# Four heads' softmax maxima at once on disjoint row groups of TensorE, and projection units issued whole

### What is the reference?

```python
def attention(h, Wqkv, bqkv, Wproj, bproj):
    B, L, _ = h.shape
    qkv = (h @ Wqkv + bqkv).reshape(B, L, 3, H, HD)
    q, k, v = jnp.moveaxis(qkv, 2, 0)
    scale = HD ** (-0.5)
    attn = jnp.einsum('blhd,bmhd->bhlm', q, k) * scale
    attn = jax.nn.softmax(attn, axis=-1)
    out = jnp.einsum('bhlm,bmhd->blhd', attn, v).reshape(B, L, D)
    return out @ Wproj + bproj
...
h = layernorm(x, g1, be1)
h = h * (1.0 + scale_msa) + shift_msa
h = attention(h, Wqkv, bqkv, Wproj, bproj)
x = x + gate_msa * h
```

### Which lines change?

The maxima are now taken from the high parts of q and k alone. A step covers one block of 128 queries and one half of the keys for four heads: four matmuls of 32 rows each, on the four disjoint row groups of TensorE, each into its own bank, so that a step fills both `s_max` tiles. A step is made every second round, so there are 16 steps for a group of four heads. VectorE reduces a step in two instructions of two heads each, and between the two it takes the low part of a dense unit; the halves are joined by a small minimum after the 16th step. A step waits until both reductions of the step before are done. Before the first window 16 steps and a lead of 3 are made, where it was 8 steps and 3. Dense units are issued whole, at rounds 2, 4 and 6, and the row of maxima is made at round 4.

```diff
 DVE_PAIRS = (7,)
-SM_USES = GPB + 1
-
-SM_AHEAD = 3
-ROW_AT = 8 - SM_AHEAD
+GH = 4
+STEPS = 2 * GPB
+LEAD = 3
+ROW_AT = 4
...
     p32 = sb("p32", [P, RING, 2, TILE], F32)
     p_lo = [sb(f"p_lo{i}", [P, 2, TILE], F16) for i in range(RING)]
-    neg_max = sb("neg_max", [P, 2, GPB], BF16)
+    neg_half = sb("neg_half", [P, 2, GH, GPB, 2], BF16)
+    neg_max = sb("neg_max", [P, 2, GH, GPB], BF16)
...
-    STARTS = {1: (3,), 2: (3, 6), 3: (0, 3, 6)}
+    PLACES = {1: (2,), 2: (2, 6), 3: (2, 4, 6)}
...
             elif h in places:
-                for at, task in zip((0, 3) if h == H - 1 else STARTS[len(places[h])], places[h]):
-                    for part in range(2):
-                        mine[h, at + part] = (task, part, 2)
+                for at, task in zip(PLACES[len(places[h])], places[h]):
+                    mine[h, at] = task
                     if task[0] == "a" and late_units[task[1]][1] % 3 == 1 and late_units[task[1]][0] == "ada":
-                        mine[divmod(8 * h + at + 2, 8)] = (("c", late_units[task[1]][1] // 3), 0, 1)
+                        mine[h, at + 1] = ("c", late_units[task[1]][1] // 3)
...
-        return (n, i) if n < H or not last else None
+        return dense[b].get((h, r))
+
+    def max_step(b, h, r):
+
+        at = 8 * (H * b + h) + r
+        q = STEPS + LEAD + at // 2
+        return q if at % 2 and q < NB * KC * STEPS else None
...
-            def late_piece(d, part):
-                kind, u = late_units[d]
-                w = late_stage[d % 2]
-                if part == 0:
-                    pe.wait_ge(late_in[d % 2], 16 * (d // 2 + 1))
-                halves = range(2 * part, 2 * part + 2)
-                return batch_rows(bg[0:NB, :], w, bv4 if kind == "att" else sil, halves)
+            def late_piece(d):
+                pe.wait_ge(late_in[d % 2], 16 * (d // 2 + 1))
+                return batch_rows(bg[0:NB, :], late_stage[d % 2], bv4 if late_units[d][0] == "att" else sil, range(KC))
 
             def dense_piece(b, h, r):
-                task, part, parts = dense[b][h, r]
+                task = dense[b][h, r]
                 kind, n = task[0], bg_at[b, task]
                 out = bg
-                if part == 0 and n:
...
-                    if part == 0 and task[1] == 0:
+                    if task[1] == 0:
                         pe.wait_ge(bg_lo, sp_at[b, ("x", task[2], 3)] + 1)
-                    mm = cols_product(out[:], task[1], task[2], range(2 * part, 2 * part + 2))
+                    if task[2] == 0:
+                        pe.wait_ge(stack_in[NST - 1], 16 * HEAD_DMAS * (HEADS_OF_SLOT * b + task[1] % KC + 1))
+                    mm = cols_product(out[:], task[1], task[2], range(KC))
                 else:
 
-                    mm = rows_product(out[:, 256 * part:256 * part + 256], 2 * task[2] + part, U_QKV + 2,
-                                      slice(256 * task[1], 256 * task[1] + 256), range(KC))
-                if part == parts - 1:
-                    mm.then_inc(bg_full, 1)
-
-            def scores_for_max(b, h, i):
-
-
-                q, k = q_st[h % NST], k_st[h % NST]
+                    for k in range(2):
+                        mm = rows_product(out[:, 256 * k:256 * k + 256], 2 * task[2] + k, U_QKV + 2,
+                                          slice(256 * task[1], 256 * task[1] + 256), range(KC))
+                mm.then_inc(bg_full, 1)
+
+            rows_made = 0
+
+            def scores_for_max(q):
+
+                (b, g), (i, j) = divmod(q // STEPS, KC), divmod(q % STEPS, 2)
+                if i == 0 and j == 0 and b:
+                    pe.wait_ge(bg_lo, max(sp_at[b - 1, ("qk", c, 1)] for c in (g, KC + g)) + 1)
+                if q:
+                    pe.wait_ge(sm_free, 2 * q)
+                if rows_made:
+                    pe.wait_ge(mrow_done, rows_made)
+                for e in range(GH):
+                    part = slice(e * HD, (e + 1) * HD)
+                    mm = nc.tensor.matmul(s_max[e // 2][:, e % 2, :], qk_hi[part, g, i * P:(i + 1) * P],
+                                          qk_hi[part, KC + g, j * TILE:(j + 1) * TILE], start=True, stop=True)
+                mm.then_inc(sm_full, 1)
+
+            def row_of_maxima(n, steps):
+                nonlocal rows_made
+                group, e = divmod(n, GH)
+                pe.wait_ge(nm_done, group + 1)
+                pe.wait_ge(sm_free, 2 * steps)
+                if rows_made:
+                    pe.wait_ge(mrow_done, rows_made)
+                rows_made += 1
+                nc.tensor.matmul(s_max[0][0:GPB, 0, 0:P], neg_max[:, group % 2, e, :], t["ident_row"][:],
+                                 start=True, stop=True).then_inc(mrow_full, 1)
...
-                        step = max_step(h, r, last)
-                        late_step = r in (ROW_AT, ROW_AT + 1)
-                        first = r % 4 == LAG and (h, r) in dense[b]
-                        if first:
-                            dense_piece(b, h, r)
+                        step = max_step(b, h, r)
+                        late_step = r == ROW_AT + 1
                         if step and not late_step:
-                            scores_for_max(b, *step)
+                            scores_for_max(step)
                         scores_for_exp(b, h, 2 * r)
                         scores_for_exp(b, h, 2 * r + 1)
                         if r >= LAG:
@@ -606,10 +610,10 @@
                         elif b:
                             use_pair(b - 1, H - 1, r - LAG + 8)
                         if r == ROW_AT and (h + 1 < H or not last):
-                            row_of_maxima(b, h + 1)
+                            row_of_maxima(H * b + h + 1, min(STEPS + LEAD + 4 * (H * b + h) + r // 2, NB * KC * STEPS))
                         if step and late_step:
-                            scores_for_max(b, *step)
-                        if (h, r) in dense[b] and not first:
+                            scores_for_max(step)
+                        if (h, r) in dense[b]:
                             dense_piece(b, h, r)
...
-            for i in range(GPB):
-                scores_for_max(0, 0, i)
-            row_of_maxima(0, 0)
-            for i in range(SM_AHEAD):
-                scores_for_max(0, 1, i)
+            for q in range(STEPS):
+                scores_for_max(q)
+            row_of_maxima(0, STEPS)
+            for q in range(STEPS, STEPS + LEAD):
+                scores_for_max(q)
...
+                nc.scalar.copy(mrow[h % 2][:], s_max[0][0:GPB, 0, 0:P]).then_inc(mrow_done, 1)
 
             def place_row(b, h):
-                act.wait_ge(mrow_done, b * H + h + 2)
+                act.wait_ge(mrow_done, b * H + h + 1)
                 act.dma_start(q_st[h % NST][STACK:STACK + 1, :].rearrange("p (i n) -> p i n", i=GPB),
                               mrow[h % 2][:]).then_inc(mrow_in[h % 2], 16)
...
-            def take_max(b, h, i):
-                e = h % 2
-                dve.wait_ge(sm_full, b * (GPB * H) + GPB * h + i + 1)
-                nc.vector.tensor_reduce(neg_max[:, e, i:i + 1], s_max[(SM_USES * h + i) % 2][:], AX_XY, ALU.max,
-                                        negate=True).then_inc(sm_free, 1)
+            def take_max(q, pairs):
+
+                group, (i, j) = q // STEPS, divmod(q % STEPS, 2)
+                dve.wait_ge(sm_full, q + 1)
+                for pair in pairs:
+                    nc.vector.tensor_reduce(neg_half[:, group % 2, 2 * pair:2 * pair + 2, i, j], s_max[pair][:], AX_X,
+                                            ALU.max, negate=True).then_inc(sm_free, 1)
+
+            def join_halves(q):
+
+                e = q // STEPS % 2
+                dve.wait_ge(sm_free, 2 * (q + 1))
+                nc.vector.tensor_tensor(neg_max[:, e], neg_half[:, e, :, :, 0], neg_half[:, e, :, :, 1],
+                                        ALU.min).then_inc(nm_done, 1)
...
                         before = (b, h - 1) if h else (b - 1, H - 1)
+                        step = max_step(b, h, r)
+                        if step:
+                            take_max(step, (0,))
                         task = filled(b, h, r)
                         if task and task[0] == "p":
                             gated_product(b, task[1], bg[:], bg_full, bg_at[b, task] + 1, gated_done)
@@ -1029,19 +1045,20 @@
                             norm_of_site(task[1])
                         elif task:
                             split_bg(b, task)
-                        step = max_step(h, r, last)
                         if step:
-                            take_max(b, *step)
+                            take_max(step, (1,))
+                            if step % STEPS == STEPS - 1:
+                                join_halves(step)
                         if r == 0 and (h or b):
                             low_part(*before, 7)
                         if r == LAG - 1 and (h or b):
                             take_pv(*before, 1)
```

(84 more changed lines are left out.)

### What did one profiled run look like?

How to read it: one execution, slowest core, us unless ns; L and a number is a source line. 1 busy time by engine, 2 the same in 40 slices (tenths; PEclk the granted TensorE clock), 3 DMA queues, 4 the chain that set the end, 5 groups by cost and what they waited for, 6 DMA issues and landing times.

```text
span 2776.6 us, 47073 instructions
## 1 busy us (share of the span) xinstructions
PE 2577.7 (93%) x19022; PEld 1312.1 (47%) x19228; DVE 1706.7 (61%) x2466; ACT 988.1 (36%) x1722; POOL 1182.5 (43%) x791
## 2 busy tenths in 40 slices
PE   8788998999988999988599999999999999999997
PEld 3334555555545555444244444444444444444443
DVE  4477777777777777786365565336553365533654
ACT  4235555555546555566242122111121111211221
POOL 1056886978787877999300211003110031100310
PEclk9899999999999999999799999999999999999999
DMA  3141102211130102210342000100010000100001
GB/s 139 54 143 35 28 21 81 64 24 24 37 101 26 24 24 61 79 25 13 114 167 91 8 8 31 39 0 8 8 37 33 1 8 8 54 16 1 8 8 68
DMA packets 47479, 119.45 MB, mean 43 GB/s; under 512 B 10031, under 2 KB 10183, under 8 KB 41854
## 3 DMA queue, kind: packets, MB, share of 16 engines
q1 hardware_dynamic: 46238, 116.26, 12.9%
q10 hardware_dynamic: 1024, 0.13, 0.0%
HBM read 72.04 MB, written 18.96 MB: 33 GB/s over the span
## 4 chain that ended last, share of the span: by engine, by line
PE 49%; DVE 1%; issue 0%; DMA 0%; POOL 0%; DVEq 0%; POOLq 0%
PE hid L1279 24%; PE acc L1294 24%; PE tp L1259 2%; DMA fx<-x_dram 0%; DVE fh_lo L1414 0%; DVE fh_hi L1412 0%; DVE fgated L1467 0%; DVE fstats L1435 0%; DVE wf_lo L1423 0%; DVE xn L1450 0%; POOL frstd L1380 0%; DVE fx L1470 0%; DVE fmv L1440 0%; DVE fvar_eps L1442 0%; DVEq L1468 0%
## 5 line engine op out<-in xcount | busy, mean ns | idle before, releaser
L852 POOL TENSOR_TENSOR p_lo<-p 128x1024 f16<-128x1024 f32 x448 | 866.5, 1951 | 329.0 <-ACT p L758 328.3
L758 ACT ACTIVATE p<-s_exp 128x512 f32<-128x512 f32 x1024 | 562.7, 596 | 478.0 <-PE s_exp L560 469.1
L996 DVE TENSOR_REDUCE neg_max<-s_max 128x1 bf16<-128x1024 f32 x512 | 621.6, 1220 | 155.4 <-PE s_max L543 144.5
L1329 ACT ACTIVATE fr<-hid,cols 128x512 f32<-128x512 f32 x256 | 176.0, 688 | 967.2 <-PE hid L1279 965.3
L1380 POOL TENSOR_TENSOR frstd<-fvar_eps,minus_half 128x4 f32<-128x4 f32 x25 | 25.6, 1023 | 1073.0 <-DVE fvar_eps L1442 1073.0
L1412 DVE CAST a_hi<-fr 128x512 f16<-128x512 f32 x256 | 123.3, 482 | 566.3 <-ACT fr L1329 566.2
L1279 PE MATMUL hid<-fh_hi,wf_hi 128*128 128x512 f16 x1024 | 389.1, 380 | 6.6 <-DVE fh_lo L1414 6.6
L1279 PE MATMUL hid<-fh_hi,wf_lo 128*128 128x512 f16 x1024 | 388.9, 380 | 4.0 <-issue 0.2
L1294 PE MATMUL acc<-wf_hi,a_lo 128*128 128x512 f16 x1024 | 388.1, 379 | 2.9
L1294 PE MATMUL acc<-wf_hi,a_hi 128*128 128x512 f16 x1024 | 388.1, 379 | 0.0
L1294 PE MATMUL acc<-wf_lo,a_hi 128*128 128x512 bf16 x968 | 366.9, 379 | 0.0
(11 more groups left out here) (192 smaller groups left out, 2993.5 us busy)
## 6 DMA issues: line engine op xcount, KB each, us to landing
fx<-x_dram SPq DMA_DIRECT2D x10, 1024.0 KB, 4.8
fgates<-in_w SPq DMA_DIRECT2D x10, 1024.0 KB, 4.8
xt<-in_x SPq DMA_DIRECT2D x8, 1024.0 KB, 9.1
q_st<-qk_hi SPq DMA_DIRECT2D x128, 64.0 KB, 2.0
k_st<-qk_hi SPq DMA_DIRECT2D x128, 64.0 KB, 2.0
xr<-in_x SPq DMA_DIRECT2D x32, 256.0 KB, 3.7
x_dram<-xr SPq DMA_DIRECT2D x32, 256.0 KB, 2.4
out<-fx SPq DMA_DIRECT2D x8, 1024.0 KB, 5.1
```

The lines of the kernel that those rows point to most:

```text
L758: nc.scalar.activation(p32[:, r % RING, i % 2, :], s_exp[i % 2][:], ACT.Exp, scale=SCALE).then_inc(exp_done, 1)
L852: nc.gpsimd.tensor_tensor(p_lo[r % RING][:].rearrange("p c n -> p (c n)"), flat, flat.bitcast(BF16)[:, 1::2], ALU.subtract).then_inc(lo_po ...
L996: nc.vector.tensor_reduce(neg_max[:, e, i:i + 1], s_max[(SM_USES * h + i) % 2][:], AX_XY, ALU.max, negate=True).then_inc(sm_free, 1)
L1329: nc.scalar.activation(r32[n % 4][:], src, func, bias=bias, scale=scale).then_inc(r32_full, 1)
```

### How long did it take before?

| what | value |
|---|---|
| median of three runs | 2779.13 us (2778.63 to 2784.34) |
| the profiled execution: own time, span | 2778.36 us, 2776.6 us |
| mean granted TensorE clock | 0.975 of full speed |
| busy, share of the span: PE, DVE, ACT, POOL | 93%, 61%, 36%, 43% |

### What was expected?

In the attention stage TensorE was taken to lead (266.75 of 290 us), VectorE and GpSimd close behind; 41 us lost bare before the first row, 23 us gained: 2779 + 41 - 23 = 2797 us, range 2745 to 2832.

### Did it help?

Slower: a run takes 3.8% more time than it did.

The changed kernel takes 2884.99 us in the median (2880.45 to 2887.56) against 2778.88 us: ratio 1.0375, 95% interval 1.0357 to 1.0394, 106 us slower.

The account below looks back on a forecast made before the run.

Parts of the forecast that it names:

- The bare time ahead of the first window: Before the first row: 8 reductions become 32 in single-buffered steps, 47 us against 10, longer lead about 4; 41 us lost.
- gain 23 us: Attention stage: 30 us kept of TensorE's saving, less 1 us for each of seven transpose heads.
- The overlap of four 32-row matmuls: Maxima steps, four per head: matmuls on disjoint row groups overlap, 0.4 to 0.5 us a step, about 1.7 us saved per head.
- I take 1.0 us for 24 heads and 0.5 for 13, 30 us: Attention heads where TensorE ends last: 24 with three dense units, 13 with two; gain left from about 1.7 us per head.
- two deductions: Attention heads: whole dense unit (2.6 us) lets ScalarE run dry; row at round 4 waits for both reductions, low part between.
- The row's wait for both reductions: Round 4: the row waits for 2 x 1.22 us with a low part between, giving back part of the saving.
- seven transpose heads: Attention stage: 1 us lost in each, since their low parts now stand behind a reduction.
- The other half of that step: Dense heads where TensorE ends last: of about 1.7 us saved, 1.0 us stays gained in 24 heads, 0.5 in 13.
- the theory of the row's wait: Windows, follow-up theory: they grew because row and next step wait for both reductions; reductions first expected 2840 to 2855 us.

### Why was the prediction wrong, and where it was right?

The main cause of the 106 us is a release that came late, not a busy engine. A step of the maxima fills both tiles, VectorE empties them with two reductions of 1.22 us and a dense unit's low part of 0.74 us between, and TensorE's row of maxima, which needs only the first tile, was made to wait for both. With the row waiting for the first reduction alone, the kernel took 2830.2 us instead of 2885.0: 55 of the 106 us. The reductions ahead of the first window are the second cause: the first exponential came 34 us later than before, and with constants in place of all 38 reductions there it came 37 us sooner again and the kernel took 2848.7 us, 36 us less, so what is lost there is carried to the end. 55 and 34 come to 89 us; the two were not mended together. The last 17 us are not isolated. With the row mended the four windows are still 15 us longer than before (9, -1, 5 and 2 us). Whole dense units alone, with the old maxima, made the windows longer by 15 us too (2794.1 us in all), but elsewhere (2, 5, 7 and 1 us), and cutting the units again in the changed kernel with the row mended cost 18 us (2848.0 against 2830.2), so the two 15 are not shown to be the same.

- The bare time ahead of the first window was forecast at +41 us. This was right in kind and nearly in size: the first exponential came 34 us later, a step there took 3.08 us (2.94 were forecast), and 5.5 us came back, since the maxima no longer wait for the stacked copies and the first step started at 108.2 instead of 113.7 us. That the change came out slower was forecast for this reason alone, and it is the smaller part of the loss: the windows, forecast to gain 23 us, lost 72.
- The overlap of four 32-row matmuls was forecast and is there: in the last eleven heads of the second window the time from a step of maxima to TensorE's next piece of work fell from 38.8 to 15.4 us, 2.1 us per head where 1.7 were estimated. In these heads 176 such matmuls are busy for 18.0 us, 0.41 us per four, while a single one lasts 0.40. The Trainium skill, TensorEngine Tiling (Array Packing), section Overview, gives up to 4x for a contraction of at most 32; by the busy time the trace agrees. By the time to the next piece of work four matmuls take 0.35 us, against 0.22 us for one of the old 96-row matmuls.
- The step that failed is "I take 1.0 us for 24 heads and 0.5 for 13, 30 us": that what is left of the saving after two deductions is still a gain of 23 us in all. The windows lost 72 us. The row's wait for both reductions was named there, but only as a part of the saving that goes back in heads where TensorE ends last. It is a cost of its own: in 55 of the 63 rows TensorE comes to the row later than before, 49 us in sum by the distances, 55 us by the run with the row mended. The same sum takes 1 us off for each of seven transpose heads (heads with a transpose as dense unit in every round); there are six, which moves it by 1 us.
- The other half of that step failed too. Even with the row mended, the eleven heads took 200.1 us against 199.8: the 24 us saved on steps went into longer waits behind the V products (17 us more) and between the two exponential scores (10 us more). The trace shows the next step waiting for the second reduction of the one before (9.4 us). That the short rounds wait for ScalarE's two exponentials, 0.6 us each, because TensorE no longer spends that time on maxima, is read from the distances and was not tested by itself. The prediction took more than half of what TensorE saved as gained wherever TensorE ends last, although before the change, from 400 to 690 us, VectorE and GpSimd were busy for 76% and 79% of the time and worked on the same tiles in turn.
- The same page of the Trainium skill, section Performance Considerations, warns that after such a speedup the evacuation of PSUM, the memory that the matmuls write, may become the bottleneck. Here the evacuation did not get longer in sum (512 reductions of 1.22 us in both kernels); what changed is that it is no longer double-buffered.
- It does not follow that VectorE's low part should go behind the two reductions, as the theory of the row's wait suggested. With both reductions taken first and the low part behind them the kernel took 2950.5 us, 66 us more: the row and the steps waited less, but the one bank of the dense units was released later, and TensorE waited there. The six transpose heads account for 31 of these us; where the rest lies is open.

### What carries over to other kernels?

When a producer's work shrinks, ask what its consumer releases and when: two tiles taken in turn that become one pair make the producer wait for the whole evacuation, however fast it is itself. Let each wait name the one tile it needs; a one-digit change of a semaphore's value gave back 55 us here. And price the fill of a pipeline when its unit grows: four heads at a time quadrupled the reductions before the first result, all of them bare.

### What was not expected of the hardware?

While the 16 steps ahead of the first window ran, TensorE was busy for 9.58 of 49 us and its granted clock fell to 0.53 in the mean of that stretch, close to its level of 1.2 GHz; four overlapping matmuls then took 0.61 us instead of 0.39. Before, the corresponding 17 us were run at 0.50 as well, so only the length of the stretch is new.

```profile
108.00:157.00 49.00, 9.58 (x64) 1.77 (x64) 37.56 (x33) 0.00 (x0) 0.00 (x0) 0.53 0.25 75
```

The lower clock cost little there: 0.22 us a step, about 4 us in 19 steps (an estimate from 0.61 and 0.39 us). It was the reductions that made the stretch long: with them left out, the first exponential came 37 us sooner although the granted clock was still only 0.60 in the mean from 108 to 121 us, while the steps ran.
